# First pair of images: the norm behind the recurrence by halves of the tokens, its turned tokens in two PSUM banks, and one table load fewer

## The chip, the cores and the metric

One Trainium2 chip, all 8 cores, one program on each. A core computes 8 of the 64 images; no core waits for another. The time is the device time of the slowest core, in microseconds. The profile is of one execution, on its slowest core (core 3).

## What is computed

A model of three parts on x of 64 images, 64 channels and 32 x 32 pixels:

```python
x = x + _L0_conv_ref(_gn(x), ...)        # diagonal recurrence: 63 steps, gates i, g, f, o
t = _to_tokens(x)                        # 1024 tokens of 64 channels for each image
t = t + _L1_attn_ref(_ln_t(t), ...)      # two-way state space layer (in_proj, conv, scan by chunks, out_proj)
t = t + _L1_ffn_ref(_ln_t(t), ...)       # 8 experts, the best 2 of them
x = _from_tokens(t, x)

def _ln_t(v, eps=1e-05):
    m = jnp.mean(v, axis=-1, keepdims=True)
    s = jnp.var(v, axis=-1, keepdims=True)
    return (v - m) / jnp.sqrt(s + eps)
```

The change is at the first `_ln_t`, for the first images that a core takes through the token layers.

## The kernel before, in words

A core holds its 8 images as 4 pairs: the two images of a pair lie on partitions 0 to 63 and 64 to 127 (channels), 1024 tokens in the free dimension. The recurrence runs over all 4 pairs at once, 63 diagonals one behind the other; each engine's program is a plain list of instructions with semaphores, written by hand. Then the pairs go through the token layers. `pairs` (L106) gives the order: `front` of pair 0, its `chunks` (8 chunks of the scan), `front` of pair 1 with what is left of pair 0, and so on; after the last pair comes `late`. The preparation of pairs 1 to 3 (tokens turned, norm, turned back) is spread over the chunks of the pair before them, by a table of steps (`SCHED`, `BEHIND`). Pair 0 has no pair before it: its preparation stands in `front` under `if before is None`, between the recurrence and the first projection, with nothing beside it.

That preparation, engine by engine:

- TensorE, `turn_in` (L532): `XI` (channels x tokens) is turned by 4 transposes of 128 x 128 for each half of 512 tokens, into PSUM bank 5. The second half waits until ScalarE has copied the first out of the bank (`res_done`).
- ScalarE, `front` (L1116): an Exp of one column (`acol`), which loads a table first; `residual` (L1002) copies each half to `RES`; `norm_square` (L991) squares all 1024 columns; a table load written by hand (L1123); `norm_root` (L995), Ln and Exp.
- VectorE, `front` (L1522): `norm_mean`, `norm_centre`, `norm_var`, `norm_scale` (L1327 to L1353), each one instruction over all 1024 columns beside short ones of 16 columns. It begins when both halves are in `RES`.
- TensorE, `turn_normed` (L544): the normed tokens `XNT` are turned back, again 4 transposes for each half into bank 5, the second half behind ScalarE's copies of the first (`xs_done`).
- ScalarE, `spread_x` (L1007, L1012): 4 copies of 64 x 512 for each half, out of the bank into the two padded buffers `XS`.
- TensorE, `raw_dt` (L554, L560): the first projection. It waits for all 8 copies. Behind it come the 40 `fill` steps (L564; the projections with the convolution among them at L578 and L583).

The `late` part of the last pair does the second norm (the one ahead of the experts) already by halves: `mean_half`, `centre_half`, `var_half`, `scale_half` (L1561 to L1582), with the semaphores `lnh_step` and `lnh_act`.

SyncE brings the next pair's `XI` from a scratch tensor (`load`, L408) once the recurrence's result is spilled (L404) and the first pair's tokens are turned (`res_T`).

Of the kernel before, what the change touches and what calls it, by code (L numbers as in the profile page):

```python
# [8 lines left out]
ALU = mybir.AluOpType  # L9
ACT = mybir.ActivationFunctionType  # L10
AX_X = mybir.AxisListType.X

P = 128
# [5 lines left out]
DIAGS = HT + WD - 1  # L19
# [72 lines left out]
class Signal:  # L92


    def __init__(self, sem, per):
        self.sem, self.per = sem, per


def await_(eng, signal, t, n):

    i, ahead = t
    eng.wait_ge(signal.sem, i * signal.per + (ahead * signal.per + n))


def pairs(eng, chunks, front, late, last):
# [13 lines left out]
def build(nc, d, out):  # L119
    with ExitStack() as ctx:  # L120
# [3 lines left out]
        def sem(name):  # L124
            return ctx.enter_context(nc.semaphore(name))
# [21 lines left out]
        def col(n, a=0, b=P):  # L147
            return cols[a:b, n:n + 1]
# [111 lines left out]
        UNITS = [(u, g, b) for u in range(NU) for g in range(PAIRS) for b in range(2)]  # L260
        NUNIT = len(UNITS)

        def signal(name, per):
            return Signal(sem(name), per)


        xi_loaded, stored = signal("xi_loaded", 16), signal("stored", 32)
        res_T, res_done = signal("res_T", 2), signal("res_done", 2)

        ln_step = [signal(f"ln{n}_step", 11 - 3 * n) for n in (1, 2)]  # L270
        ln_act = [signal(f"ln{n}_act", 3 - n) for n in (1, 2)]
        ln_root = [signal(f"ln{n}_root", n) for n in (1, 2)]
        xs_T, xs_done = signal("xs_T", 2), signal("xs_done", 8)
        dt_mm, dt_act, dt_step = signal("dt_mm", 2), signal("dt_act", 4), signal("dt_step", 13)
        u_done = signal("u_done", 1)
# [187 lines left out]
        def _(pe):  # L463
# [62 lines left out]
            def turn(dst, src, k, signal):  # L526

                t = nc.tensor.transpose(dst[:, Q * (k % KH):Q * (k % KH + 1)], src[:, Q * k:Q * k + Q], ident[:])  # L528
                if k % KH == KH - 1:
                    t.then_inc(signal.sem, 1)  # L530

            def turn_in(t, u):  # L532

                if u == 0:
                    if t == (0, 0):
                        pe.wait_ge(resid_done, DIAGS)
                    else:
                        await_(pe, xi_loaded, t, 0)
                else:
                    await_(pe, res_done, t, 1)  # L540
                for k in range(KH * u, KH * u + KH):
                    turn(ps[:, 5, :], XI, k, res_T)

            def turn_normed(t, u):  # L544

                if u == 0:
                    await_(pe, ln_step[0], t, 8)
                else:
                    await_(pe, xs_done, t, 4)
                for k in range(KH * u, KH * u + KH):  # L550
                    turn(ps[:, 5, :], XNT, k, xs_T)
# [166 lines left out]
            def front(t, before, _):  # L718
                if before is None:
                    for u in range(NU):  # L720
                        turn_in(t, u)
                    for u in range(NU):
                        turn_normed(t, u)
                    raw_dt(t)
                for j in range(STEPS):
                    if j < NF:
                        fill(t, j)
                    for f in OWN.get(j, ()):
                        f(t, before)
                    if before is not None:  # L730
                        for f in LATE.get(j, ()):
                            f(before, t)
# [223 lines left out]
        def _(act):  # L956
# [18 lines left out]
            for n in range(DIAGS):  # L975
                r0, r1 = span(n)
                N, par = G4 * (r1 - r0), n % 2
                to = lambda g: whole_gate(g, n, N)
                act.wait_ge(gate_mm, 4 * n + 1)
                if n >= 2:  # L980
                    act.wait_ge(c_ready, n - 1)
                do(to(GATE_O), to(GATE_O), ACT.Sigmoid, bias=0.0).then_inc(gate_done, 1)  # L982
                act.wait_ge(gate_mm, 4 * n + 2)
                do(to(GATE_I), to(GATE_I), ACT.Sigmoid, bias=0.0).then_inc(gate_done, 1)
                act.wait_ge(gate_mm, 4 * n + 3)
                do(SF[par][:, 0:N], to(GATE_F), ACT.Sigmoid, bias=0.0).then_inc(gate_done, 1)
                act.wait_ge(gate_mm, 4 * n + 4)
                do(GG[par][:, 0:N], to(GATE_G), ACT.Tanh, bias=0.0).then_inc(gate_done, 1)  # L988
            act.wait_ge(h_ready, DIAGS)
            act.wait_ge(setup_step, SETUP)  # L990
            def norm_square(t, n):  # L991
# [124 lines left out]
            def front(t, before, _):  # L1116
                if before is None:
                    act.wait_ge(w_loaded, W_ALL)
                    do(acol[:], col(C_ALOG), ACT.Exp, bias=0.0).then_inc(acol_done, 1)
                    for u in range(NU):  # L1120
                        residual(t, u)
                    norm_square(t, 0)
                    act.preload_act_table_set(LNSET)  # L1123
                    norm_root(t)
                    for u in range(NU):
                        spread_x(t, u)

                    act.wait_ge(spilled, SPILLED)
                for j in range(-1, STEPS):
                    if 0 <= j < NF:  # L1130
                        fill(t, j, before)
                    for f in OWN.get(j, ()):
                        f(t, before)
                    if before is not None:
                        for f in LATE.get(j, ()):
                            f(before, t)
# [85 lines left out]
        def _(dve):  # L1222
# [117 lines left out]
            def norm_scale(t, n):  # L1340
# [11 lines left out]
                    factor = -0.5 * ROOT_C  # L1352
                stt(XNT3, XNT3, factor, LNS[:, 3, :].unsqueeze(2).to_broadcast([P, 16, C]), ALU.mult, ALU.mult).then_inc(ln_step[n].sem, 1)  # L1353

            def then_dt(t, n, ins):
                ins.then_inc(dt_step.sem, 1)
                await_(dve, dt_step, t, n)
# [163 lines left out]

            def front(t, before, stored_pair):  # L1522
                if before is None:
                    await_(dve, res_done, t, 2)
                    norm_mean(t, 0, RES3)
                    norm_centre(t, 0, RES3)
                    norm_var(t, 0)
                    norm_scale(t, 0)
                if stored_pair is not None:
                    await_(dve, stored, stored_pair, 32)  # L1530
                dt_relu(t)
                for j in range(STEPS):
                    if j < NF:
                        fill(t, j, before)
                    for f in OWN.get(j, ()):
                        f(t)
                    if before is not None:
                        for f in LATE.get(j, ()):
                            f(before)

            def late(t):
# [9 lines left out]
                    r = HOLD[:, HALF * u:HALF * u + HALF]  # L1551
                    tt(r, r, ps[:, TURN_AT[u], :], ALU.add).then_inc(o_add.sem, 1)

                def then(u, n, ins):
                    ins.then_inc(lnh_step[u], 1)
                    dve.wait_ge(lnh_step[u], n)

                rows = lambda u: slice(8 * u, 8 * u + 8)

                def mean_half(n):  # L1560
                    u = HALVES[n]  # L1561
                    await_(dve, o_add, t, n + 1)
                    then(u, 1, nc.vector.reduce_sum(LNS[:, 0, rows(u)], HOLD3[:, rows(u), :], axis=AX_X))
                    ts(LNS[:, 1, rows(u)], LNS[:, 0, rows(u)], 1.0 / C, None, ALU.mult).then_inc(lnh_step[u], 1)

                def centre_half(u):
                    dve.wait_ge(lnh_step[u], 2)
                    tt(XNT3[:, rows(u), :], HOLD3[:, rows(u), :], LNS[:, 1, rows(u)].unsqueeze(2).to_broadcast([P, 8, C]),
                       ALU.subtract).then_inc(lnh_step[u], 1)

                def var_half(u):
                    dve.wait_ge(lnh_act[u], 1)
                    nc.vector.reduce_sum(LNS[:, 2, rows(u)], SQ3[:, rows(u), :], axis=AX_X).then_inc(lnh_step[u], 1)

                def scale_half(u):
                    v, y, w = LNS[:, 2, rows(u)], LNS[:, 3, rows(u)], LNS[:, 0, rows(u)]
                    dve.wait_ge(lnh_act[u], 3)
                    then(u, 5, tt(w, y, y, ALU.mult))
                    then(u, 6, stt(w, v, C * EPS, w, ALU.add, ALU.mult))
                    then(u, 7, stt(y, w, 3.0, y, ALU.subtract, ALU.mult))  # L1580
                    x = XNT3[:, rows(u), :]
                    stt(x, x, -0.5 * ROOT_C, y.unsqueeze(2).to_broadcast([P, 8, C]), ALU.mult, ALU.mult).then_inc(lnh_step[u], 1)  # L1582

                first, second = HALVES
                scale_piece(t, 2)
                sum_half(0)
# [1 line left out]
                sum_half(1)  # L1588
                await_(dve, hold_done, t, 1)
                add_half(0)  # L1590
                mean_half(0)
                add_half(1)
                centre_half(first)
                mean_half(1)
                centre_half(second)
                var_half(first)
                var_half(second)
                scale_half(first)
                scale_half(second)
                select(t, first)  # L1600
                select(t, second)
                for i, (u, g, b) in enumerate(UNITS_LAST):
# [296 lines left out]
```

## Time and profile before

| | |
|---|---|
| time, median of 3 runs | 647.92 us (642.51, 647.92, 664.8) |
| the profiled execution | 642.33 us |
| its span on the slowest core, core 3 | 640.5 us |
| spans of the 8 cores | 631.4 to 640.5 us |
| mean granted TensorE clock of the cores | 0.882 to 0.911 |
| busy: TensorE matmul, VectorE, ScalarE, GpSimd | 82%, 65%, 52%, 40% of the span |
| instructions | 18754 |

The span runs from the first to the last instruction of core 3; 1.8 us of the execution's own time lie around it. The granted clock is a share of full speed: 1.0 is 2.4 GHz, 0.5 is 1.2 GHz. The busy shares are means over stages of quite different kinds; the stage of the change is 129 to 148 us of the span.

### The profile page before, as it was taken

To read this page: it belongs to the slowest core of one execution; us is meant where nothing else is said; L and a number is where in the kernel's file an instruction comes from. 1 tells how busy PE (TensorE), PEld (TensorE's weight loads), DVE (VectorE), ACT (ScalarE), POOL (GpSimd) and SP (SyncE) were. 2 spreads that over 40 slices of the span, in tenths; PEclk is the share of its full clock that TensorE was granted. 3 is DMA by queue.
4 is the path that set the end of the run, shared out by engine and by line. 5 is a ranking of instruction groups with operands and counts; after the bars stand their busy time and mean duration, and the time that the engine had idled before them with its cause. 6 is when DMAs were issued, how large, how long until landed. Compare 5 with 4: busy or idle time off the path is not lost.

```text
span 640.5 us, 18754 instructions; the slowest of 8 cores (631.4 to 640.5 us)
## 1 busy us (share of the span) xinstructions
PE 523.8 (82%) x7912; PEld 323.0 (50%) x7912; DVE 416.7 (65%) x858; ACT 331.8 (52%) x738; POOL 257.3 (40%) x365
## 2 busy tenths in 40 slices
PE   0069999728978989979898996998989899899487
PEld 0057776612346763345486432646752354585251
DVE  0648778634645855867768486875955867765674
ACT  0065555456564669482355875614669481357400
POOL 0114555400537860422388207207950522497000
PEclk9999999857995979989878999796979969889759
DMA  8300001110600100620110032201000620100021
GB/s 221 110 3 5 4 5 37 59 46 0 132 0 2 37 3 0 132 65 1 35 36 3 1 69 63 67 2 35 3 3 1 131 66 1 35 4 4 3 64 33
DMA packets 10572, 24.33 MB, mean 38 GB/s; under 512 B 2524, under 2 KB 5752, under 8 KB 9464
## 3 DMA queue, kind: packets, MB, share of 16 engines
q1 hardware_dynamic: 8952, 21.58, 13.8%
q10 hardware_dynamic: 1536, 1.55, 1.0%
q8 instruction: 62, 1.02, 0.7%
q14 instruction: 22, 0.18, 0.1%
HBM read 6.87 MB, written 3.67 MB: 16 GB/s over the span
## 4 chain that ended last, share of the span: by engine, by line
PE 56%; DVE 21%; ACT 13%; issue 4%; POOL 2%; ACTq 2%; DMA 1%; DVEq 0%; POOLq 0%
PE ps L479 9%; PE ps L583 7%; PE ps L861 5%; PE ps L876 5%; PE ps L605 4%; DVE sb_work L1627 4%; PE ps L686 3%; PE ps L528 3%; PE ps L578 3%; PE ps L594 3%; PE ps L885 2%; PE ps L670 2%; ACT sb_work L1012 2%; DVE sb_work L1422 2%; DVE sb_work L1334 2%
## 5 line engine op out<-in xcount | busy, mean ns | idle before, releaser
L1206 ACT ACTIVATE sb_work<-ps 128x512 f32<-128x512 f32 x128 | 71.4, 599 | 63.3 <-PE ps L848 63.2
L1627 DVE TENSOR_TENSOR sb_work<-sb_work,ps 128x512 f32<-128x512 f32 x96 | 61.5, 682 | 45.9 <-ACT sb_work L1211 32.7
L479 PE MATMUL ps<-sb_work 64*64 64x128 f32 (+31 forms) x2536 | 82.6, 268 | 4.1 <-issue 2.0
L1708 POOL TENSOR_TENSOR sb_work<-sb_work,sb_hdelta 128x512 bf16<-128x512 f32 x32 | 37.3, 1200 | 113.4 <-DVE sb_work L1389 113.4
L479 PEld LDWEIGHTS ps<-sb_work 64*64 64x64 f32 x2536 | 67.3, 142 | 14.4 <-DVE sb_work L1310 10.3
L1743 POOL TENSOR_TENSOR sb_work<-sb_work 128x256 f32<-128x256 f32 x56 | 43.8, 801 | 46.0 <-DVE sb_work L1422 46.0
L861 PE MATMUL ps<-sb_work 32*128 32x128 f32 x256 | 54.3, 341 | 6.5 <-DVE sb_work L1627 6.2
L583 PE MATMUL ps<-sb_work,sb_wc 128*128 128x512 f32 x128 | 57.3, 598 | 0.0
L1751 POOL TENSOR_TENSOR sb_work<-sb_work 128x512 f32<-128x512 f32 x32 | 40.6, 1267 | 34.2 <-ACT sb_work L1206 34.1
L1769 POOL TENSOR_TENSOR sb_work<-sb_work 128x256 f32<-128x256 f32 x64 | 48.2, 773 | 8.1 <-DVE sb_work L1654 8.0
L861 PEld LDWEIGHTS ps<-sb_work 32*128 32x128 f32 x256 | 40.9, 224 | 18.4 <-PE ps L861 8.2
L1690 POOL TENSOR_TENSOR sb_work<-sb_work 128x128 f32<-128x128 f32 (+30 forms) x62 | 24.6, 397 | 61.5 <-ACT sb_work L988 35.0
L876 PE MATMUL ps<-sb_work 128*32 128x128 f32 x1024 | 45.2, 326 | 0.6 <-DVE sb_work L1654 0.3
L1316 DVE TENSOR_TENSOR ps<-ps,sb_work 64x128 f32<-64x128 f32 (+30 forms) x124 | 33.4, 269 | 14.3 <-ACT sb_work L988 9.9
L1035 ACT ACTIVATE sb_work<-ps,sb_cols 128x512 f32<-128x512 f32 x48 | 31.5, 685 | 18.5 <-PE ps L583 16.7
L583 PEld LDWEIGHTS ps<-sb_work,sb_wc 128*128 128x128 f32 x128 | 23.4, 189 | 31.6 <-issue 30.9
L1722 POOL TENSOR_TENSOR sb_work<-sb_work 128x1024 f32<-128x1024 f32 x8 | 18.7, 2359 | 51.3 <-DVE sb_work L1418 51.3
L1506 DVE TENSOR_TENSOR sb_work<-sb_work,ps 128x512 f32<-128x512 f32 x48 | 30.8, 684 | 12.2 <-PE ps L670 11.9
L876 PEld LDWEIGHTS ps<-sb_work 128*32 128x32 f32 x1024 | 32.2, 129 | 10.4 <-issue 5.0
L528 PE MATMUL ps<-sb_ident,sb_work 128*128 128x128 f32 x120 | 25.2, 361 | 13.9 <-DVE sb_work L1353 10.2
L982 ACT ACTIVATE ps<-ps 128x128 f32<-128x128 f32 (+31 forms) x63 | 14.8, 236 | 40.3 <-PE ps L479 40.2
L1654 DVE SCALAR_TENSOR_TENSOR sb_work<-sb_work,sb_cols,ps 128x256 f32<-128x256 f32 x64 | 28.2, 476 | 9.8 <-PE ps L885 9.8
(218 smaller groups left out, 1083.4 us busy)
## 6 DMA issues: line engine op xcount, KB each, us to landing
sb_work<-sb_work SPq DMA_DIRECT2D x44, 256.0 KB, 4.7
sb_work<-t_scratch SPq DMA_DIRECT2D x3, 512.0 KB, 4.1
out<-sb_work SPq DMA_DIRECT2D x6, 256.0 KB, 3.4
sb_work<-in_x SPq DMA_DIRECT2D x4, 256.0 KB, 8.0
sb_work<-in_x ACTq DMA_DIRECT2D x4, 256.0 KB, 6.8
sb_work<-sb_work SPq DMA_DIRECT2D x8, 128.0 KB, 2.4
t_scratch<-sb_work SPq DMA_DIRECT2D x1, 768.0 KB, 4.1
sb_reset<-in_reset SPq DMA_DIRECT2D x1, 512.0 KB, 8.0
```

Source lines behind the costliest of these rows:

```text
L479: ins = mm(to(h), w[rows, m], rhs[rows], start=start, stop=stop, skip_group_check=True, tile_position=(C * h, C * (h ^ GATE_AT[g][2])))
L528: t = nc.tensor.transpose(dst[:, Q * (k % KH):Q * (k % KH + 1)], src[:, Q * k:Q * k + Q], ident[:])
L583: ins = mm(o, wc[:, e, jj, 0:DI], xs[:, a:a + HALF], start=jj == 0, stop=jj == 1)
L861: ins = mm(ps[:, 4, Q * q:Q * q + Q], BCS[p0:p0 + 32, b, Q * c:Q * c + Q], C4[p0:p0 + 32, q, Q * c:Q * c + Q], start=True, stop=True, tile ...
L876: ins = mm(ps[hs, bank, ys], XDT[:, q, c, hs], LMS[k % 2][:, q, h, :], start=q % 2 == 0, stop=k == 0, skip_group_check=True, tile_position ...
L1206: do(LMS[k % 2][:, q, :, :], ps[:, q, :].rearrange("p (h t) -> p h t", h=HEADS), ACT.Exp, bias=0.0).then_inc(exp_done.sem, 1)
L1316: tt(ig[mine], gate(GATE_I, n, h, N), GG[par][other, 0:N], ALU.mult).then_inc(ig_done, 1)
L1627: tt(LM[:, q, :, :], LM[:, q, :, :], ps[:, 4, Q * q:Q * q + Q].unsqueeze(1).to_broadcast([P, HEADS, Q]), ALU.mult).then_inc(m_done.sem, 1)
L1708: tt(V[:, k, :, :], W2[:, Q * k:Q * k + Q].unsqueeze(1).to_broadcast([P, HEADS, Q]), hdelta[:].unsqueeze(2).to_broadcast([P, HEADS, Q]), A ...
L1743: tt(hv(XDEC[:, k % 2, 2 * e:2 * e + 2, :]), hv(XDT[:, 2 * e:2 * e + 2, c, :]), ZT[:, c, 2 * e:2 * e + 2, HEADS:2 * HEADS].unsqueeze(3).to ...
L1751: tt(LM, LM, GS[k % 2].unsqueeze(1).to_broadcast([P, HEADS, Q]), ALU.mult).then_inc(mp_done.sem, 1)
L1769: tt(SZ[:, qs, cs], SZ[:, qs, cs], XC[:, qs, cs], ALU.mult).then_inc(yg_done.sem, 1)
```

## The change

- `turn_first` turns the first half into bank 5 and the second into bank 4 (`FIRST_AT`), with no wait between the halves. `turn_first_normed` does the same with the normed tokens; each half waits only for its own `lnf_step`.
- ScalarE has one table load, written ahead of its wait for the recurrence's end, of the set that has Ln and Exp. The Exp of `acol` comes behind the two copies to `RES`.
- The norm runs by halves of 512 columns, with the functions that `late` had (now shared) and semaphores of its own (`lnf_step`, `lnf_act`): both means, both centres, both variances, both scales.
- ScalarE spreads only the first half (4 copies); VectorE spreads the second (4 copies of 64 x 512 from bank 4).
- The counts of the other pairs' waits shift by one pair (`skip`); `late` calls the shared functions in the same order as before.

```diff
 def await_(eng, signal, t, n):
     i, ahead = t
-    eng.wait_ge(signal.sem, i * signal.per + (ahead * signal.per + n))
+    eng.wait_ge(signal.sem, (i + ahead - signal.skip) * signal.per + n)
...
+        lnf_step, lnf_act = ([sem(f"{n}{u}") for u in range(NU)] for n in ("lnf_step", "lnf_act"))
+        FIRST_AT = (5, 4)
...
+            def turn_first(u):
+                if u == 0:
+                    pe.wait_ge(resid_done, DIAGS)
+                for k in range(KH * u, KH * u + KH):
+                    turn(ps[:, FIRST_AT[u], :], XI, k, res_T)
+
+            def turn_first_normed(u):
+                pe.wait_ge(lnf_step[u], 8)
+                for k in range(KH * u, KH * u + KH):
+                    turn(ps[:, FIRST_AT[u], :], XNT, k, xs_T)
...
             def front(t, before, _):
                 if before is None:
                     for u in range(NU):
-                        turn_in(t, u)
+                        turn_first(u)
                     for u in range(NU):
-                        turn_normed(t, u)
+                        turn_first_normed(u)
                     raw_dt(t)
...
+            act.preload_act_table_set(LNSET)
             act.wait_ge(h_ready, DIAGS)
             act.wait_ge(setup_step, SETUP)
...
                     act.wait_ge(w_loaded, W_ALL)
+                    for u in range(NU):
+                        await_(act, res_T, t, u + 1)
+                        do(RES[:, HALF * u:HALF * u + HALF], ps[:, FIRST_AT[u], :], ACT.Copy).then_inc(res_done.sem, 1)
                     do(acol[:], col(C_ALOG), ACT.Exp, bias=0.0).then_inc(acol_done, 1)
                     for u in range(NU):
-                        residual(t, u)
-                    norm_square(t, 0)
-                    act.preload_act_table_set(LNSET)
-                    norm_root(t)
+                        us = slice(HALF * u, HALF * u + HALF)
+                        act.wait_ge(lnf_step[u], 3)
+                        do(SQ[:, us], XNT[:, us], ACT.Square, bias=0.0).then_inc(lnf_act[u], 1)
                     for u in range(NU):
-                        spread_x(t, u)
+                        ns = slice(8 * u, 8 * u + 8)
+                        act.wait_ge(lnf_step[u], 4)
+                        do(LNS[:, 3, ns], LNS[:, 2, ns], ACT.Ln, bias=col(C_LNEPS)).then_inc(lnf_act[u], 1)
+                        act.wait_ge(lnf_act[u], 2)
+                        do(LNS[:, 3, ns], LNS[:, 3, ns], ACT.Exp, scale=-0.5, bias=0.0).then_inc(lnf_act[u], 1)
+
+                    spread_x(t, 0)
...
                 if before is None:
-                    await_(dve, res_done, t, 2)
-                    norm_mean(t, 0, RES3)
-                    norm_centre(t, 0, RES3)
-                    norm_var(t, 0)
-                    norm_scale(t, 0)
+                    for u in range(NU):
+                        await_(dve, res_done, t, u + 1)
+                        mean_half(u, RES3, lnf_step)
+                    for u in range(NU):
+                        centre_half(u, RES3, lnf_step)
+                    for u in range(NU):
+                        var_half(u, lnf_step, lnf_act)
+                    for u in range(NU):
+                        scale_half(u, lnf_step, lnf_act)
+                    await_(dve, xs_T, t, 2)
+                    for b in range(2):
+                        for h in range(2):
+                            c0 = PAD + HALF + h
+                            cp(XS[b][C * h:C * h + C, c0:c0 + HALF], ps[C * b:C * b + C, FIRST_AT[1], :]).then_inc(xs_done.sem, 1)
```

`mean_half` (a sum over the channels of 512 columns, then a product of 8 columns), `centre_half`, `var_half` and `scale_half` (three instructions of 8 columns, one of 512) are the functions of `late`, with the buffer and the semaphores as arguments.

## Rows read from the trace of the kernel before

**Rows 1.** Spans and mean granted clocks, the slowest and the fastest core

```profile
core 3: 640.5 us, clock 0.885
core 6: 631.4 us, clock 0.911
```

**Rows 2.** Chain of waits, core 3, 118 to 160 us: start us, us, what

```profile
129.32 1.28 ACT L1119
...
132.51 0.61 ACT sb_work L1004
...
133.14 1.23 DVE sb_work L1328
...
136.93 1.28 ACT L1123
...
141.87 0.59 ACT sb_work L1012
...
147.37 0.60 ACT sb_work L1012
...
148.02 3.64 PE ps L560 x16
151.66 7.69 PE ps L578 x32
```

**Rows 3.** Timeline, core 3, same stretch: start us, us, engine, line, operation, shapes

```profile
129.40 1.08 PE L528 MATMUL ps<-sb_ident,sb_work 128*128 128x128 f32 x4 [0.32 <-ACT sb_work L988]
130.61 0.20 ACT L1119 ACTIVATE sb_acol<-sb_cols 128x1 f32<-128x1 f32 x1
...
136.95 1.22 DVE L1338 TENSOR_REDUCE sb_work<-sb_work 128x16 f32<-128x1024 f32 x1 [1.12 <-ACT sb_work L993]
```

**Rows 4.** Timeline, core 3, the norm by halves in the last pair

```profile
600.56 0.69 DVE L1568 TENSOR_TENSOR sb_work<-sb_work 128x512 f32<-128x512 f32 x1
601.16 0.68 DVE L1563 TENSOR_REDUCE sb_work<-sb_work 128x8 f32<-128x512 f32 x1
...
601.88 0.17 DVE L1564 TENSOR_SCALAR sb_work<-sb_work 128x8 f32<-128x8 f32 x1
602.08 0.69 DVE L1568 TENSOR_TENSOR sb_work<-sb_work 128x512 f32<-128x512 f32 x1
...
605.41 2.32 PE L772 MATMUL ps<-sb_ident,sb_work 128*128 128x128 f32 x8 [6.17 <-DVE sb_work L1582]
...
606.56 0.60 ACT L1172 ACTIVATE sb_work<-ps 128x512 f32<-128x512 f32 x1 [1.83 <-PE ps L772]
...
607.77 0.60 ACT L1172 ACTIVATE sb_work<-ps 128x512 f32<-128x512 f32 x1 [0.61 <-PE ps L772]
```

**Rows 5.** Timeline, core 3, VectorE instructions near to its four new copies

```profile
77.83 0.63 DVE L1316 TENSOR_TENSOR ps<-ps,sb_work 64x128 f32<-64x128 f32 x2
...
150.80 0.75 DVE L1363 TENSOR_SCALAR sb_work<-ps,sb_cols 128x512 f32<-128x512 f32 x1 [10.13 <-ACT sb_work L1018]
...
624.16 1.28 DVE L1608 TENSOR_TENSOR sb_work<-sb_work,ps 128x512 f32<-128x512 f32 x2 [1.48 <-PE ps L791]
```

**Rows 6.** VectorE groups by shape, core 3: line, operation, shapes | busy, mean ns

```profile
L1316 DVE TENSOR_TENSOR ps<-ps,sb_work 64x128 f32<-64x128 f32 x64 | 19.2, 300 | 8.5 <-ACT sb_work L988 6.4
```

**Rows 7.** Busy time by stretch, core 3; granted clock is the third last number

```profile
129.30:148.02 18.72, 4.43 (x17) 2.86 (x17) 5.59 (x8) 10.18 (x17) 0.00 (x0) 0.50 0.13 39
148.02:151.66 3.64, 3.64 (x18) 0.66 (x20) 0.75 (x1) 0.69 (x1) 0.00 (x0) 0.50 0.00 0
151.66:159.35 7.69, 7.69 (x33) 2.35 (x33) 5.41 (x4) 6.04 (x7) 0.00 (x0) 0.91 0.00 0
159.35:173.30 13.95, 13.95 (x34) 5.98 (x34) 11.69 (x10) 6.53 (x9) 6.38 (x5) 1.00 0.70 152
```

**Rows 8.** Timeline, first projection on core 5, and busy time by stretch there

```profile
148.81 3.24 PE L560 MATMUL ps<-sb_work,sb_wdt 128*32 128x512 f32 x16 [2.53 <-ACT sb_work L1012]
...
148.02:151.66 3.64, 2.85 (x16) 0.59 (x16) 0.06 (x1) 1.40 (x3) 0.00 (x0) 0.52 0.00 0
```

More of the change, by code:

```diff
@@ L92, with __init__ @@
 class Signal:
-    def __init__(self, sem, per):
-        self.sem, self.per = sem, per
+    def __init__(self, sem, per, skip=0):
+        self.sem, self.per, self.skip = sem, per, skip
 def await_(eng, signal, t, n):
     i, ahead = t
-    eng.wait_ge(signal.sem, i * signal.per + (ahead * signal.per + n))
+    eng.wait_ge(signal.sem, (i + ahead - signal.skip) * signal.per + n)
 def pairs(eng, chunks, front, late, last):
@@ L261, in build, with signal @@
         NUNIT = len(UNITS)
-        def signal(name, per):
-            return Signal(sem(name), per)
+        def signal(name, per, skip=0):
+            return Signal(sem(name), per, skip)
         xi_loaded, stored = signal("xi_loaded", 16), signal("stored", 32)
         res_T, res_done = signal("res_T", 2), signal("res_done", 2)
-        ln_step = [signal(f"ln{n}_step", 11 - 3 * n) for n in (1, 2)]
-        ln_act = [signal(f"ln{n}_act", 3 - n) for n in (1, 2)]
-        ln_root = [signal(f"ln{n}_root", n) for n in (1, 2)]
+        ln_step = [signal(f"ln{n}_step", 11 - 3 * n, 2 - n) for n in (1, 2)]
+        ln_act = [signal(f"ln{n}_act", 3 - n, 2 - n) for n in (1, 2)]
+        ln_root = [signal(f"ln{n}_root", n, 2 - n) for n in (1, 2)]
+        lnf_step, lnf_act = ([sem(f"{n}{u}") for u in range(NU)] for n in ("lnf_step", "lnf_act"))
+        FIRST_AT = (5, 4)
         xs_T, xs_done = signal("xs_T", 2), signal("xs_done", 8)
@@ L534, in turn_in @@
                 if u == 0:
[L535 to L538, printed above, removed]
+                    await_(pe, xi_loaded, t, 0)
                 else:
@@ L1353, in norm_scale, with then_half, mean_half, centre_half @@
                 stt(XNT3, XNT3, factor, LNS[:, 3, :].unsqueeze(2).to_broadcast([P, 16, C]), ALU.mult, ALU.mult).then_inc(ln_step[n].sem, 1)
+            half_rows = lambda u: slice(8 * u, 8 * u + 8)
+            def then_half(step, u, n, ins):
+                ins.then_inc(step[u], 1)
+                dve.wait_ge(step[u], n)
+            def mean_half(u, src, step):
+                ns = half_rows(u)
+                then_half(step, u, 1, nc.vector.reduce_sum(LNS[:, 0, ns], src[:, ns, :], axis=AX_X))
+                ts(LNS[:, 1, ns], LNS[:, 0, ns], 1.0 / C, None, ALU.mult).then_inc(step[u], 1)
+            def centre_half(u, src, step):
+                ns = half_rows(u)
+                dve.wait_ge(step[u], 2)
+                tt(XNT3[:, ns, :], src[:, ns, :], LNS[:, 1, ns].unsqueeze(2).to_broadcast([P, 8, C]), ALU.subtract).then_inc(step[u], 1)
+            def var_half(u, step, done):
+                ns = half_rows(u)
+                dve.wait_ge(done[u], 1)
+                nc.vector.reduce_sum(LNS[:, 2, ns], SQ3[:, ns, :], axis=AX_X).then_inc(step[u], 1)
+            def scale_half(u, step, done):
+                ns = half_rows(u)
+                v, y, w = LNS[:, 2, ns], LNS[:, 3, ns], LNS[:, 0, ns]
+                dve.wait_ge(done[u], 3)
+                then_half(step, u, 5, tt(w, y, y, ALU.mult))
+                then_half(step, u, 6, stt(w, v, C * EPS, w, ALU.add, ALU.mult))
+                then_half(step, u, 7, stt(y, w, 3.0, y, ALU.subtract, ALU.mult))
+                x = XNT3[:, ns, :]
+                stt(x, x, -0.5 * ROOT_C, y.unsqueeze(2).to_broadcast([P, 8, C]), ALU.mult, ALU.mult).then_inc(step[u], 1)
             def then_dt(t, n, ins):
@@ L1552, in add_half @@
                     tt(r, r, ps[:, TURN_AT[u], :], ALU.add).then_inc(o_add.sem, 1)
[L1554 to L1582, printed above, removed]
                 first, second = HALVES
@@ L1590, in late @@
                 add_half(0)
-                mean_half(0)
+                await_(dve, o_add, t, 1)
+                mean_half(first, HOLD3, lnh_step)
                 add_half(1)
[L1593 to L1599, printed above, removed]
+                centre_half(first, HOLD3, lnh_step)
+                await_(dve, o_add, t, 2)
+                mean_half(second, HOLD3, lnh_step)
+                centre_half(second, HOLD3, lnh_step)
+                for u in HALVES:
+                    var_half(u, lnh_step, lnh_act)
+                for u in HALVES:
+                    scale_half(u, lnh_step, lnh_act)
                 select(t, first)
```

## The prediction, made before the changed kernel ran

> **What bounds the kernel now.** I read the spans of the cores first [rows 1]: the slowest takes 640.5 us and the fastest 631.4 us with the same program, and the slower one has the lower granted clock. So 9 us of an execution's time hang on the clock that a core is granted, and the slowest of eight draws the worst. Any gain has to be seen against that.
>
> Next I read the chain of waits, which says what ended last at each moment, and cut it to the stage of the change [rows 2]. From ScalarE's table load at 129.32 to the start of the first projection (L560) at 148.02 it jumps from engine to engine without a gap: load, copies, VectorE's sum, and so on to the last of eight ScalarE copies at 147.37. The reader is to see that no engine bounds here; the stage is one long line of waits, and TensorE stands idle in 14.3 of 18.72 us [rows 7]. Every microsecond taken out of this line brings the first projection forward by as much.
>
> Whether that reaches the end is read behind it: from 148.02 to 173.30 TensorE is busy all the time (3.64 of 3.64, 7.69 of 7.69, 13.95 of 13.95) [rows 7], in work that depends on the first projection's inputs alone. There is no slack in which a gain could sink, and every later wait is for work that moves forward with it.
>
> **The change part by part.** I build the new line on the old times, from the moment the recurrence ends.
>
> *Turning in.* TensorE starts its four transposes at 129.40 and needs 1.08 us [rows 3]. With a bank for each half the second four follow at once: done at 129.40 + 2 x 1.08 = 131.56. ScalarE's table load runs from 129.32 to 130.60 [rows 2], so the first copy goes from 130.62 to 131.23 (0.61, as the copy at 132.51) and the second from about 131.6 to 132.2. The load costs nothing, as the transposes hide it; with a faster turn it would cost up to 0.1. The Exp of one column, 0.20 [rows 3], moves into the time in which ScalarE waits for VectorE, and its result is wanted only by VectorE behind the first projection: nothing.
>
> Here a page would have it otherwise. The Trainium skill, "ScalarE: Activation LUTs", What ACT_TABLE_LOAD costs, says that a switch costs a drain of about 1.38 us besides the load's 1.28 us; by it the copies would start at 131.98 and the second end at 133.2, and this line would be 1.0 us longer. The row speaks against it: the Exp starts at 130.61, 0.01 us behind the load's end.
>
> *The norm.* The mean of the first half (sum and product, 0.72 + 0.17 [rows 4]) runs from 131.25 to 132.14 in the shadow of the second half's turn. The second half's sum starts at 132.24; before, the sum over both started at 133.14 [rows 2], so 0.90 us are won. From there `late` is the measure, since it runs the very same functions on halves of the same size at the same low clock. Sum to product 0.72 (601.16 to 601.88), product to centre 0.20 (601.88 to 602.08), one centre to the next instruction 0.60 (600.56 to 601.16): the second centre starts at 132.24 + 0.72 + 0.20 + 0.60 = 133.76. From the second centre's start to the moment when the second half is turned and a copy of it can start `late` takes 607.77 - 602.08 = 5.69 us [rows 4]; that holds squares, sums, Ln and Exp, three short instructions for each half, the scale and four transposes for each. So the second half is ready at 139.45. Before, the first half was ready at 141.87, 8.73 us behind the sum's start; now the second is 7.21 us behind it: 1.52 us won.
>
> What the second table load (L1123) was worth must be read with care. The chain names it for 1.28 us at 136.93, but VectorE's sum of squares ran beside it from 136.95 to 138.17 [rows 3], and Ln needs both. Taken away alone it would have won some 0.05 us. In the new order it would be felt, as sums of half the length cover only part of it; its absence is in `late`'s rows already, where no load stands between square and Ln.
>
> *The spread.* ScalarE's four copies of the first half start 1.21 us ahead of the second half's (606.56 to 607.77 [rows 4]), at 138.24, and four copies of 0.61 take 2.44 us, so they end at 140.7. VectorE's four are new. No row shows a 64 x 512 copy out of PSUM on VectorE. Nearest are instructions of 128 x 512 that read PSUM: 0.68 us, of which the next one hides 0.08 (two in 1.28), and 0.75 us with two column operands [rows 5]. Where an instruction's partitions alternate between the lower and the upper 64, as here, two of 0.30 us [rows 6] take 0.63 [rows 5], so nothing is hidden and 0.03 is added. I take 4 x 0.68 + 3 x 0.03 = 2.81 us, by the alternating rows; the bounds are 0.68 + 3 x 0.60 = 2.48 and 4 x 0.75 + 3 x 0.03 = 3.09. So `XS` is full at 142.26, and with the 0.05 from the last copy's end to L560 (147.97 to 148.02) the projection starts at 142.31. ScalarE, at 140.7, has 1.6 us of cover. Before, from the first copy at 141.87 to the last one's end took 6.10 us; now it is 2.81: 3.29 us won.
>
> VectorE's wait for the second turned half has only the relu (L1363) queued behind it, which waits for the projection anyway. ScalarE's waits have its own spread behind them. SyncE's next load waits for the spill and for a turn that now comes earlier: nothing.
>
> *Other edits.* The shifted counts and the shared functions add no instruction and no wait; `late` keeps its order: nothing, unless the order of instructions differs, which the text of the diff excludes.
>
> The sum: 0.90 + 1.52 + 3.29 = 5.71 us (148.02 - 142.31), with VectorE's bounds 5.4 to 6.0.
>
> **The clock.** TensorE is at 0.50, 1.2 GHz, from before 129 until behind the projection's start [rows 7]. In the stretch from 151.66 a mean of 0.91 over 7.69 us is 2 x 0.09 x 7.69 = 1.4 us at the low level, so the rise came at 153.0, 5.0 us behind the start at 148.02. On core 5, 0.52 over 3.64 us puts it at 151.5, 2.7 us behind its start at 148.81 [rows 8]. Work behind an earlier start pays half of the lag in either case. I take the lag as unchanged: on this core it can win 1.2 us (a lag like core 5's) or, with the rise ahead of the projection, 2.5; the loss is open to the other side.
>
> **The rivals.**
>
> *The clock rises before the projection.* The eight transposes of the normed half now end at 139.45, some 2.9 us ahead of L560, with idle time between them and it; before, that idle time was 2.53 us, and the clock had not risen. So the trace speaks against it. It would win 5.0 / 2 = 2.5 us more.
>
> *ScalarE is not free when the load ends.* If some 1.4 us lay between the load at 130.60 and the first copy, both copies would come 1.0 us later and 4.7 us would be won. The 0.01 us between load and Exp speak against it [rows 2, 3]. This is what the page named above would have.
>
> *The gain is there and doesn't show.* The slowest core differs from the fastest by 9.1 us [rows 1], more than the change is worth. If the changed kernel's slowest core draws worse clocks in the later chunks, the time stays where it was.
>
> *Slower: the clock stays low in the fills.* The place is the stretch from 148.02 to 173.30, where TensorE has no slack. Each further microsecond at 1.2 GHz costs half. If the new rhythm of TensorE (two bursts of eight transposes with longer pauses) kept the clock low through the fills, from 153.0 to 173.3, 20.3 us would cost 10.1 and leave the kernel 4.4 us slower; it turns from win to loss at 11.4 us more than the 5.0. Against it speaks that TensorE is busy without a break from L560 on, in both kernels, and that neither core here stayed low for more than 5.0 us of that.
>
> **How the numbers follow.** The profiled execution took 642.33 us, 1.8 over its span; with 5.71 us less that is 636.6. It lies at the low end of the runs shown: the median of 647.92 is 5.6 us above it, the lowest run beside it at 642.51. I take the mean of 642.33, 642.51 and 647.92, 644.2, as the base of a typical run: 644.2 - 5.7 = 638.5 for the likeliest case, chance 0.65. The rivals on the same base: clock earlier 636.0 (0.10), late copies 639.5 (0.03), gain not seen 644.2 (0.17), slower 648.6 (0.05). The likeliest case's own range is 634 to 643. To hold the time 8 times in 10, it must reach the case in which nothing shows, up to the median of before, and on the low side a draw in which all cores are like the faster ones: 631.4 + 1.8 - 5.7 = 627.5 is the end of that, and seldom. I give 631 to 647.
>
> A change of about 2% is what a measurement of this kernel can tell from none. 5.7 of 644 is 0.9%, well inside. Over 2% faster takes the earlier clock and a lucky draw: 0.07. Over 2% slower takes the slow fills and more: 0.03. Within: 0.90, as the cases of 0 to 5.7 us won and the slow one at its 4.4 all lie there.
>
> **What would show it.** In the changed profile: eight transposes without a gap from the recurrence's end; no table load between square and Ln; second half turned some 10.1 us behind the recurrence's last gate (139.45 - 129.32) and L560 13.0 us behind it instead of 18.7; VectorE's four copies at 0.71 us from start to start; ScalarE's done 1.6 us before them. Wrong would be a projection that starts later than 14 us behind that gate, or one on time with a clock that stays at 0.50 for much longer than 5 us behind it.

## The result and the profile after

The changed kernel took 637.59 us in the median (635.43 to 639.72, 4 runs), the kernel before 645.26 with one run more than the three shown above. The ratio is 0.9898, with a 95% interval of 0.986 to 0.9935: about 1% faster, 6.6 us, inside the 2% that count as no change. Forecast were 638.5 us, and 5.71 us less. That the median lies within 1 us of the forecast is in part luck: the interval stands for 4.2 to 9.0 us less, and the profiled execution took 638.0 us, where the same sum gave 636.6. Executions in a slower state (the cores of one die slower, at a lower clock, or a time over 1.5% above the fastest of the same kernel) are left out of all ratios.

Spans and granted clocks after, the slowest and the fastest core:

```profile
core 3: 636.2 us, clock 0.891
core 7: 625.1 us, clock 0.914
```

The cores still lie 11.1 us apart, as they did before with 9.1 [rows 1].

The chain of waits of the changed kernel on core 3, 118 to 160 us: start us, us, what. L1002 is the table load, L1135 the copies to `RES`, L1386 the half sum, L1392 the centre, L1140 the squares, L1397 the sum of squares, L1407 the scale, L532 a turn, L1591 VectorE's copies, L573 the first projection, L591 the first fills.

```profile
128.92 1.24 ACT L1002
...
130.21 0.61 ACT sb_work L1135
130.82 0.02 issue
130.84 0.70 DVE sb_work L1386
...
131.73 0.60 DVE sb_work L1386
...
132.53 0.60 DVE sb_work L1392
133.13 0.02 issue
133.15 0.64 ACT sb_work L1140
133.79 0.02 issue
133.81 1.29 DVE sb_work L1397 x2
...
136.92 0.70 DVE sb_work L1407
137.62 0.04 issue
137.67 1.13 PE ps L532 x4
138.80 0.02 issue
138.82 0.68 DVE sb_work L1591
...
141.73 3.64 PE ps L573 x16
145.37 7.03 PE ps L591 x32
```

The stage from the table load to the first projection takes 141.73 - 128.92 = 12.81 us; before, it took 148.02 - 129.32 = 18.70 [rows 2]. That is 5.89 less. It is the same on all eight cores to 0.02 us (12.80 and 12.81), and so were all readings of this stage in the runs below. So it is the measure of the experiments; the whole time, which moves by 9 to 11 us from core to core, is not.

The timeline beside it, core 3:

```profile
129.00 1.94 PE L532 MATMUL ps<-sb_ident,sb_work 128*128 128x128 f32 x8 [0.32 <-ACT sb_work L1001]
...
130.98 0.60 ACT L1135 ACTIVATE sb_work<-ps 128x512 f32<-128x512 f32 x1 [0.17 <-PE ps L532]
...
134.54 0.30 ACT L1144 ACTIVATE sb_work<-sb_work,sb_cols 128x8 f32<-128x8 f32 x1 [0.15 <-DVE sb_work L1397]
...
137.61 2.44 ACT L1026 ACTIVATE sb_work<-ps 64x512 f32<-64x512 f32 x4 [1.94 <-PE ps L532]
...
138.82 2.85 DVE L1591 COPY sb_work<-ps 64x512 f32<-64x512 f32 x4 [1.21 <-PE ps L532]
```

All that was foretold of the order is there: eight transposes without a gap, Ln right behind the sum of squares, ScalarE's spread (to 140.05) covered by VectorE's (to 141.67).

Behind the projection the picture is another. Busy time by stretch, core 3; the granted clock is the third last number:

```profile
141.73:145.37 3.64, 3.64 (x18) 0.67 (x20) 0.75 (x1) 0.69 (x1) 0.00 (x0) 0.51 0.00 0
145.37:152.40 7.03, 7.03 (x33) 2.23 (x33) 4.75 (x4) 5.93 (x7) 0.00 (x0) 1.00 0.00 0
152.40:169.07 16.67, 16.67 (x34) 6.95 (x34) 12.35 (x10) 6.63 (x9) 8.44 (x7) 0.83 0.58 127
```

The clock rose 3.6 us behind the projection's start (0.51 over its 3.64 us) instead of 5.0, so the first fills take 7.03 us instead of 7.69 [rows 2]. But the next ones (L596) take 16.67 us where they took 13.95 [rows 7] for the same 32 matmuls, at a granted clock of 0.83 in the mean. On this core 6.95 us were won when these fills begin: 5.89 by the stage, 0.40 by a recurrence that ended earlier here, which the change does not touch, and 0.66 by the clock. Then 2.7 were lost in them. At the first projection of the second pair 4.25 us are left, and the span ends 4.3 us earlier. That projection before and after, core 3:

```profile
238.46 1.93 PE L560 MATMUL ps<-sb_work,sb_wdt 128*32 128x512 f32 x16 [0.46 <-ACT sb_work L1012]
...
234.21 1.93 PE L573 MATMUL ps<-sb_work,sb_wdt 128*32 128x512 f32 x16 [0.45 <-ACT sb_work L1026]
```

Whether the change causes this loss was the main thing to find out.

### The profile page after: what moved, and what is told of

Its sections match the earlier page's. It is cut to its first block, busy times and chain, and to the rows that moved or that the text cites. A ratio compares the mean times of both kernels' runs of the same rounds, so it can differ in the third digit from the quotient of the medians.

```text
span 636.2 us, 18765 instructions; the slowest of 8 cores (625.1 to 636.2 us)
## 1 busy us (share of the span) xinstructions
PE 522.5 (82%) x7912; PEld 321.0 (50%) x7912; DVE 420.2 (66%) x870; ACT 328.4 (52%) x736; POOL 257.2 (40%) x365
## 4 chain that ended last, share of the span: by engine, by line
PE 55%; DVE 23%; ACT 12%; issue 5%; ACTq 2%; POOL 2%; DMA 1%; DVEq 0%; POOLq 0%
PE ps L483 9%; PE ps L596 8%; PE ps L874 4%; PE ps L889 4%; DVE sb_work L1662 4%; PE ps L618 4%; PE ps L699 3%; PE ps L591 3%; PE ps L532 3%; PE ps L898 2%; DVE sb_work L1476 2%; PE ps L607 2%; PE ps L683 2%; PE ps L599 2%; DVE sb_work L1356 2%
## 5 line engine op out<-in xcount | busy, mean ns | idle before, releaser
L596 PE MATMUL ps<-sb_work,sb_wc 128*128 128x512 f32 x128 | 60.1, 621 | 0.0
L596 PEld LDWEIGHTS ps<-sb_work,sb_wc 128*128 128x128 f32 x128 | 24.4, 197 | 33.4 <-issue 31.9
L898 PE MATMUL ps<-sb_work 32*32 32x128 f32 x896 | 33.6, 292 | 0.0
```

The lines of the kernel that those rows point to most:

```text
L596: ins = mm(o, wc[:, e, jj, 0:DI], xs[:, a:a + HALF], start=jj == 0, stop=jj == 1)
L898: ins = mm(ps[hs, bank, ys], ST[hs, q, :], ED[hs, q, Q * c:Q * c + Q], start=False, stop=True, skip_group_check=True, tile_position=(32 * ...
```

## The experiments

**What the second table load was worth.** Before, the chain gave it 1.28 us, beside VectorE's sum of squares. First the kernel before without it:

```diff
+            act.preload_act_table_set(LNSET)
             act.wait_ge(h_ready, DIAGS)
...
                     norm_square(t, 0)
-                    act.preload_act_table_set(LNSET)
                     norm_root(t)
```

> The kernel before, with its second table load alone taken away (the Ln/Exp set is loaded once, when the recurrence ends). The measure is the stage from that load to the start of the first projection, 18.70 us before and 12.81 us in the changed kernel, on eight cores. Theory (the load was covered by VectorE's sum of squares, which ends 0.04 us before Ln could start anyway): 18.66 us. Rival (the chain of waits at its face value, 1.28 us of load): 17.4 us. On the clock in the fills behind it (1.00 before, 0.81 in the changed kernel's profile): if 0.81 belongs to the changed kernel, 1.00 here; if it is drawn anew in each execution, either.

Measured: a stage of 18.66 to 18.68 us on eight cores, 0.03 less than before. Its timeline, core 6:

```profile
134.76 1.06 ACT L994 ACTIVATE sb_work<-sb_work 128x1024 f32<-128x1024 f32 x1 [2.76 <-DVE sb_work L1334]
135.85 1.22 DVE L1338 TENSOR_REDUCE sb_work<-sb_work 128x16 f32<-128x1024 f32 x1 [1.12 <-ACT sb_work L994]
137.10 0.31 ACT L999 ACTIVATE sb_work<-sb_work,sb_cols 128x16 f32<-128x16 f32 x1 [1.29 <-DVE sb_work L1338]
```

No load stands between square and Ln, and ScalarE now idles 1.29 us for the sum. The chain's 1.28 us were not to be had by this edit alone. Then the load put back into the changed kernel:

```diff
-            act.preload_act_table_set(LNSET)
+            act.preload_act_table_set("exp_and_others")
             act.wait_ge(h_ready, DIAGS)
...
                         do(SQ[:, us], XNT[:, us], ACT.Square, bias=0.0).then_inc(lnf_act[u], 1)
+                    act.preload_act_table_set(LNSET)
```

> The changed kernel with the second table load put back between the squares and Ln (another set is loaded when the recurrence ends). Theory (with sums of half the length the load is no longer covered: Ln starts at 135.68 instead of 134.54): stage 13.95 us, 1.14 more. Rival (covered as it was in the kernel before): 12.8 to 12.9 us. Clock in the fills: 0.81 on several cores if it belongs to the changed kernel.

Measured: 13.96 and 13.97 us, 1.16 more. Core 1:

```profile
133.47 1.23 ACT L1140 ACTIVATE sb_work<-sb_work 128x512 f32<-128x512 f32 x2 [1.49 <-DVE sb_work L1393]
134.72 1.28 ACT L1141 ACT_TABLE_LOAD   x1
136.01 0.30 ACT L1145 ACTIVATE sb_work<-sb_work,sb_cols 128x8 f32<-128x8 f32 x1
```

The same load is worth 0.03 us in the old order and 1.16 in the new one, where the sum of the first half (begun at 134.13) is long done when the load ends at 136.00. The edit pays because the halves came with it.

**Who wins at the spread.** The changed kernel with VectorE's four copies given to ScalarE:

```diff
                     spread_x(t, 0)
+                    await_(act, xs_T, t, 2)
+                    for b in range(2):
+                        for h in range(2):
+                            c0 = PAD + HALF + h
+                            do(XS[b][C * h:C * h + C, c0:c0 + HALF], ps[C * b:C * b + C, FIRST_AT[1], :], ACT.Copy).then_inc(xs_done.sem, 1)
...
-                    await_(dve, xs_T, t, 2)
-                    for b in range(2):
-                        for h in range(2):
-                            c0 = PAD + HALF + h
-                            cp(XS[b][C * h:C * h + C, c0:c0 + HALF], ps[C * b:C * b + C, FIRST_AT[1], :]).then_inc(xs_done.sem, 1)
```

> The changed kernel with both halves spread by ScalarE, in two banks. Theory (ScalarE begins with the first half 1.2 us earlier and needs 8 x 0.61 us, to 142.5 instead of 141.68): stage 13.6 us, 0.8 more, so that VectorE's part of the 3.29 us is small and the second bank's is large. Rival (VectorE's copies are what wins at the spread): 16.1 us.

Measured: 13.65 and 13.66 us, 0.85 more. And with VectorE's copies kept, but one bank:

```diff
                 pe.wait_ge(lnf_step[u], 8)
+                if u:
+                    pe.wait_ge(xs_done.sem, 4)
                 for k in range(KH * u, KH * u + KH):
-                    turn(ps[:, FIRST_AT[u], :], XNT, k, xs_T)
+                    turn(ps[:, 5, :], XNT, k, xs_T)
...
-                            cp(XS[b][C * h:C * h + C, c0:c0 + HALF], ps[C * b:C * b + C, FIRST_AT[1], :]).then_inc(xs_done.sem, 1)
+                            cp(XS[b][C * h:C * h + C, c0:c0 + HALF], ps[C * b:C * b + C, 5, :]).then_inc(xs_done.sem, 1)
```

> The changed kernel with both normed halves turned into one bank, so that the second turn waits for ScalarE's four copies of the first; VectorE still spreads the second half. Theory: the second turn starts at 140.08 instead of 137.66, stage 15.2 us, 2.4 more. Rival (the bank does not matter, since VectorE's copies are the last in any case): 12.8 us.

Measured: 15.30 to 15.32 us, 2.50 more. Core 4:

```profile
137.91 2.44 ACT L1028 ACTIVATE sb_work<-ps 64x512 f32<-64x512 f32 x4 [1.94 <-PE ps L532]
...
140.50 1.09 PE L532 MATMUL ps<-sb_ident,sb_work 128*128 128x128 f32 x4 [2.62 <-ACT sb_work L1028]
141.62 2.85 DVE L1593 COPY sb_work<-ps 64x512 f32<-64x512 f32 x4 [3.71 <-PE ps L532]
```

TensorE waits 2.62 us for the bank, and VectorE behind it. Of what is won at the spread, the second bank carries the most; the second engine adds 0.85 us, as ScalarE alone would begin 1.2 us ahead of it. The two do not simply add. From the first copy's start to the last one's end the spread took 6.10 us with one bank and ScalarE alone (the kernel before), 6.56 with one bank and both engines (137.91 to 144.47), 4.90 with two banks and ScalarE alone (core 4, 138.44 to 143.34) and 4.06 with both (137.61 to 141.67). So behind a single bank VectorE's slower copies lose; the second engine pays because the bank came with it.

**What the halves of the norm are worth.** The changed kernel with the norm over 1024 columns at a time:

```diff
...
-                    for u in range(NU):
-                        await_(dve, res_done, t, u + 1)
-                        mean_half(u, RES3, lnf_step)
...
+                    await_(dve, res_done, t, 2)
+                    whole_norm(RES3, lnf_step[0], lnf_act[0])
```

Left out here are `whole_norm` itself, ScalarE's squares, Ln and Exp over all columns, and the wait of both turns for the one scale.

> The changed kernel with the norm over all 1024 columns in one instruction each, as before; the two banks, the single table load and VectorE's spread stay. Theory (walked through with the durations of the kernel before: sum at 131.60, centre 133.06, squares 134.33, sum of squares 135.41, scale to 139.12, second half turned at 141.2, VectorE's copies to 144.1): stage 15.2 us, 2.4 more than the changed kernel's 12.81. Rival (the halves are worth what the prediction's term for the norm says, 1.52): 14.3 us.

Measured: 15.15 to 15.17 us, 2.35 more, as walked through. The single edits undone cost 1.16 (the load), 2.50 (the bank), 0.85 (the engine) and 2.35 us (the halves): more together than the 5.89 won, so they are not shares of it. The two banks of the first turn were not undone by themselves; what they are worth is read from the timeline alone.

**A way to take more.** The first half of the projection needs only the first half's copies, and both engines have idle time around them. First the wait alone was split:

```diff
...
+            def raw_dt_half(u):
+                if u:
+                    pe.wait_ge(xsf_done[0], 4)
+                pe.wait_ge(xsf_done[u], 4)
...
-                    raw_dt(t)
+                    for u in range(NU):
+                        raw_dt_half(u)
...
```

> The changed kernel with the first projection's wait split: its first half of the tokens starts when ScalarE's four copies are done, its second when VectorE's are. Theory: the projection starts 11.2 us behind the table load instead of 12.81, and the fills, which follow its 3.64 us without a gap, at 14.8 instead of 16.45, 1.6 earlier, with the clock's rise about as far behind the projection's start as before. Rival: the projection starts early, but the second half's copies or a later rise of the clock hold the fills at 16.4.

Measured: the projection starts 11.18 or 11.19 us behind the load. The first fill starts 14.76 or 14.77 us behind it on seven cores (14.35 on the one whose clock rose within the projection), where it was 16.38 on most in the changed kernel. Then the copies shared out anew, ScalarE's first and VectorE's behind it:

```diff
...
+                    for b, h in ((0, 0), (0, 1), (1, 0)):
+                        if b:
+                            act.wait_ge(xsd_done, 1)
...
+                    act.wait_ge(xsf_done[1], 1)
+                    do(XS[0][C:P, PAD + HALF + 1:PAD + HALF + 1 + HALF], ps[0:C, FIRST_AT[1], :], ACT.Copy).then_inc(xsf_done[1], 1)
...
+                    await_(dve, xs_T, t, 1)
+                    cp(XS[1][C:P, PAD + 1:PAD + 1 + HALF], ps[C:P, FIRST_AT[0], :]).then_inc(xsd_done, 1)
                     await_(dve, xs_T, t, 2)
+                    for b, h in ((0, 0), (1, 0), (1, 1)):
...
```

> The split, and the copies shared out anew: VectorE takes one of the first half's four in its idle time, ScalarE one of the second half's. Theory: projection 10.6 us behind the table load, fills at 14.2 us (2.2 earlier than the changed kernel's 16.45); that is 0.35% of the time, less than five rounds can tell, so the stage decides: against before 0.985 to 0.99 where the changed kernel has 0.99. Rival: the time of the changed kernel, since the fills are held by something else.

> The kernel with the split projection and the copies shared out anew once more, for a ratio with an interval against the kernel before. Theory (8.3 us off the way to the fills in the mean of the cores, 29.6 us to some 21.8 less half a lag of the clock, all of it kept): 0.987, between 0.983 and 0.991; projection 10.57 us behind the table load on all cores. Rival (what comes earlier at the fills is lost behind them): 0.990 or above, as in the changed kernel.

Measured in both: 10.56 to 10.58 us to the projection, 14.1 to the first fill on most cores. Core 4 of the second:

```profile
136.18 1.82 ACT L1169 ACTIVATE sb_work<-ps 64x512 f32<-64x512 f32 x3 [1.93 <-PE ps L534]
136.21 0.69 DVE L1611 COPY sb_work<-ps 64x512 f32<-64x512 f32 x1
137.39 2.14 DVE L1615 COPY sb_work<-ps 64x512 f32<-64x512 f32 x3 [0.48 <-PE ps L534]
138.06 3.64 PE L577 MATMUL ps<-sb_work,sb_wdt 128*32 128x512 f32 x16 [0.71 <-ACT sb_work L1169]
```

The later fills (L583 before) begin 29.6 us behind the load in the kernel before, in the mean of eight cores, 23.9 in the changed one and 21.8 here. In time the verdict is weaker: of the second set two executions are left to compare, 632.7 and 630.7 us, beside two of the kernel before on that chip, 649.4 and 642.2; of the first set one, 632.3, beside five of the kernel before, 651.7 to 655.9. That is too few for an interval, so neither the theory's ratio nor the rival's is decided; that it is faster than the changed kernel is shown for the stage and not for the whole time.

**Whose loss is the slow clock in the fills?** The changed kernel once more, unchanged:

> The changed kernel again, unchanged, beside the kernel before on the same chip. Theory (6.3 us less up to the fills, nothing given back in the mean): ratio 0.990, stage 12.81 us on all cores, and a clock in the fills of 0.81 on some pairs of cores and 1.00 on others, drawn anew. Rival (the 0.81 in the fills belongs to the change and gives back 2.7 us): ratio 0.994 and 0.81 on nearly all cores.

Measured: 0.9875, interval 0.9829 to 0.9921, against the kernel before on the same chip. The stage is 12.80 or 12.81 us on every core. The later fills on core 4 and on core 6, busy time by stretch:

```profile
150.80:164.80 14.00, 14.00 (x36) 6.03 (x34) 12.43 (x10) 6.53 (x9) 5.69 (x4) 1.00 0.70 151
...
152.90:170.00 17.10, 17.10 (x36) 7.09 (x34) 11.82 (x10) 6.63 (x9) 9.39 (x8) 0.81 0.57 124
```

One core has 1.00 and 14.0 us, the other 0.81 and 17.1 us, in one execution of one program. In it four cores of eight were at 0.81. In the kernel before without its load, whose projection starts as late as ever, it was six; in the others none, two, four or six (none in the first profile of before, and none in the second of the shared-out copies). Only in the first profile of the changed kernel was it all eight, each for 11.6 to 15.2 us between 152 and 175 us; so core 0 and core 4:

```profile
160.00:174.00 14.00, 13.88 (x32) 5.58 (x32) 6.59 (x5) 6.74 (x10) 10.28 (x8) 0.81 0.47 105
...
153.00:159.00 6.00, 6.00 (x12) 2.46 (x12) 5.86 (x5) 1.61 (x4) 0.00 (x0) 0.81 0.86 172
```

So the rival falls as it was put: the 0.81 occurs without the change and is missing on cores with it. Whether the change makes it somewhat more frequent these few profiles can't tell.

What the change is worth where the clock is the same can be read from them. From the table load to the first projection of the second pair, cores at 1.00 took 106.1 to 110.9 us in the kernel before (eight cores, mean 108.6) and 100.2 to 103.7 here (four, mean 101.8). Cores at 0.81 took 111.2 to 113.9 us in the kernel before without its load (six, mean 111.9) and 105.3 to 107.5 here (four, mean 105.9). At either clock the means differ by 6.0 to 6.7 us, so nothing of the stage's 5.89 is seen to be lost on the way; each kernel stands there with one execution.

## Why the prediction was right, and where it missed

**The line of waits as what bounds the stage, and the gain's way to the end:** right. A stage shorter by 5.89 us brought 6.6 us (ratio 0.9898), and 0.9875 in the second measurement; 5.71 of the base of 644.2, 0.991, lies in both intervals. At equal clock the whole of it is still there at the second pair's projection.

**Turning in:** its term missed by 0.2 us. The prediction put the second half's transposes at 2 x 1.08 us; eight in a row take 1.94, so the second four add only 0.86. The second copy came 2.06 us behind the load's start, not 2.28. That the first load would be hidden held to 0.1 us: the first copy waits for it, starting at 130.21, 0.01 us behind its end, but the first four transposes, 1.08 us from 129.00, are done only 0.1 us before; and the second copy waits for TensorE.

**The norm:** ready for the copy 138.82 - 128.92 = 9.90 us behind the load, foretold 10.13, of which 0.2 is the turn. `late`'s rows were the right measure: from the second centre's start to the copy's, 5.69 foretold, 5.78 measured (133.04 to 138.82). But the term's size, 1.52, is no measure of what the halves do: it counts from the first turned half before to the second one after. Undone by itself with the banks in place, the edit costs 2.35 us.

**The second load's worth:** right in both directions, some 0.05 against 0.03 measured in the old order, and felt in the new, 1.16.

**The spread:** 2.81 us for VectorE's copies, 2.85 measured, by the rows with alternating partitions; the overlapped bound of 2.48 was wrong. The 1.6 us of cover for ScalarE came out as 1.62.

**The clock:** the lag was taken as unchanged. On this core it fell from 5.0 to 3.6 us, which is a draw; in the mean of eight cores the way from the projection to the later fills is 10.9 us before and 11.1 after, so it did hold. The step that failed is the one behind it, that in the fills there is nothing in which a gain could sink: it took their 13.95 us at 1.00 for given. They run at 1.00 or at 0.81, and on the profiled core the 0.81 took 2.7 us. The rival of a gain that doesn't show, by worse clocks later on, is what this one execution shows in part; over the runs the likeliest case held. Neither the early rise of the clock nor the half clock through the fills came.

The Trainium skill, "ScalarE: Activation LUTs", What ACT_TABLE_LOAD costs, adds a drain to each table load. Three loads in these rows (128.92, 129.32 before, and 134.72, the one put back) are followed by the next ScalarE instruction 0.01 us behind their end, and the one at 134.72 begins 0.02 us behind the squares, so the rows decide against a cost of 2.66 us in this kernel.

## What to carry to other kernels

A chain of waits names the last releaser, not the price: an instruction that ends within 0.05 us of another one, as the load did with the sum, is worth only that difference until the other is shortened too. Where a stage is a line of waits between engines, a second buffer between two of them (a PSUM bank, 2.5 us here) can be worth more than a second engine (0.85), which may even lose without it. When the whole time is moved by the granted clock, measure the stage, on all cores, and compare cores at the same clock.

## What the runs showed of the hardware

The granted clock has a third value beside 0.50 and 1.00: 0.81, held through 14 us and more of unbroken matmuls, which then take 17.1 us instead of 14.0. In every profile here it came to cores two by two (0 and 1, 2 and 3, and so on) and differed from execution to execution. The kernel with the load put back, cores 1 and 2, the same stretch:

```profile
161.00:172.00 11.00, 11.00 (x23) 4.33 (x23) 5.04 (x4) 4.72 (x7) 10.27 (x8) 0.81 0.41 97
...
161.00:172.00 11.00, 10.69 (x32) 3.86 (x30) 5.10 (x4) 7.31 (x12) 10.22 (x8) 1.00 0.42 97
```

The Trainium skill, "TensorE: Matmul & The Clock Gate", Seeing it yourself, describes a peak-current limit that takes a whole die to 13/16 of the clock once a third core of the die has started dense matmuls. The value agrees (13/16 is 0.8125), and so does the condition, as all cores of a die are in their matmuls here. But in this execution cores 0 and 1 are held at 0.81 while cores 2 and 3 of the same die run at 1.00, busy for 10.69 of 11 us; in these runs it went by pairs of cores. Why one pair is held and not the other stays open.

VectorE's copies of 64 x 512 out of PSUM, which write lower and upper partitions in turn, start 0.71 to 0.73 us apart and do not overlap, where instructions over all 128 partitions start 0.60 apart [rows 4], also two that read PSUM [rows 5]. Whether the half height or the turn from one half to the other does it, no run here separates.
